# A gated graph layer: sums made already transposed, edges three steps ahead instead of five, message rows one step ahead instead of two

### Which function is being tuned?

```python
h = jnp.maximum(_layernorm(x, axis=-1), 0.0)
# gated layer, on h
xs, xd = h[src], h[dst]
att = jax.nn.sigmoid(xs @ W_att[:d] + xd @ W_att[d:] + b_att)
messages = (xs @ W_msg + b_msg) * att
aggregated = jax.ops.segment_sum(messages, dst, num_segments=num_nodes)
gi = aggregated @ W_ih.T + b_ih
gh = h @ W_hh.T + b_hh
r = jax.nn.sigmoid(i_r + h_r)          # i_*, h_*: thirds of gi and gh
z = jax.nn.sigmoid(i_z + h_z)
n = jnp.tanh(i_n + r * h_n)
h_new = (1.0 - z) * n + z * h
x = x + gamma * (h_new - mean) * rsqrt(var + 1e-5) + beta   # mean, var over all nodes
```

### Which lines change?

In the gated layer alone the lead of the edges becomes 3 steps (`LEAD_G`), rows are loaded 1 step ahead (`AHEAD_G`) and 7 edge steps are gathered ahead (`GATHERED_G`, was 9; the layer's distance between gather and first use stays). The sums matmul swaps its operands: the rows are now the stationary one and the selection matrix the moving one, so the result is the transposed sums. ScalarE writes them straight to `aT`; the transposes of `summed` and `bring_sums` go. The transposes of the nodes are issued half a step earlier, between the products of the node features and those of the sums. On ScalarE the edge ReLU is split in two parts and moved to the end of the step, and `evacuate_h` and `node_relu` move forward.

```diff
+LEAD_G, AHEAD_G, GATHERED_G = 3, 1, 7
...
                     def body(i):
                         if has(i, NODES_AHEAD):
                             load_nodes(i.plus(NODES_AHEAD))
-                        if has(i, AHEAD):
-                            load_rows(sp, s["agg"], ms, wl, i.plus(AHEAD), D)
-                        if has(i, LEAD):
-                            store_messages(sp, s["msg"], ms, i.plus(LEAD), D)
+                        if has(i, AHEAD_G):
+                            load_rows(sp, s["agg"], ms, wl, i.plus(AHEAD_G), D)
+                        if has(i, LEAD_G):
+                            store_messages(sp, s["msg"], ms, i.plus(LEAD_G), D)
                         wait_apart(sp, s["new"], i.value * 2 + 2)
...
-                            act.wait_ge(s["atr"], g)
-                        act.activation(summed, psum[:, 1, :], ACT.Copy).then_inc(s["base"], 1)
+                            act.wait_ge(s["sums"], g)
+                        act.activation(aT[:], psum[:, 1, :], ACT.Copy).then_inc(s["aT"], 1)
...
                     def body(i):
                         if i.at_least(1):
                             gates(i.plus(-1), 1)
-                        evacuate_h(i, 0)
                         evacuate_sums(i, 0)
                         if i.at_least(1):
                             candidate(i.plus(-1), 1)
-                        if has(i, LEAD + 1):
-                            edge_relu(i.plus(LEAD + 1))
-                        if has(i, LEAD):
-                            edge_sigmoid(i.plus(LEAD))
-                        if has(i, LEAD):
-                            edge_messages(i.plus(LEAD))
+                        if has(i, 1):
+                            node_relu(i.plus(1), 0)
+                        evacuate_h(i, 1)
+                        if has(i, LEAD_G):
+                            edge_sigmoid(i.plus(LEAD_G))
+                            edge_messages(i.plus(LEAD_G))
                         gates(i, 0)
-                        evacuate_h(i, 1)
                         evacuate_sums(i, 1)
                         candidate(i, 0)
+                        if has(i, LEAD_G + 1):
+                            edge_relu(i.plus(LEAD_G + 1), 0)
                         if has(i, 1):
-                            node_relu(i.plus(1), 0)
+                            evacuate_h(i.plus(1), 0)
+                        if has(i, LEAD_G + 1):
+                            edge_relu(i.plus(LEAD_G + 1), 1)
+                        if has(i, 1):
                             node_relu(i.plus(1), 1)
...
-                    def bring_sums(i, c):
-                        g, later = group(i, c)
-                        dve.wait_ge(s["atr"], g + 1)
-                        if later:
-
-                            dve.wait_ge(s["sums"], g)
-                        dve.tensor_copy(aT[:], psum[:, 0, :]).then_inc(s["aT"], 1)
-
...
+                    def half(i, c):
+                        g, later = group(i, c)
                         ready(pe, wl, sel_made, i, c)
 
-                        pe.wait_ge(s["part"], i.value + (LEAD + c) if has(i, LEAD - 1 + c) else ITERS)
-                        sums(pe, i, c, 1, None).then_inc(s["agg"], 1)
+                        pe.wait_ge(s["part"], i.value + (LEAD_G + c) if has(i, LEAD_G - 1 + c) else ITERS)
+                        for j in range(J):
+                            mm = pe.matmul(psum[:, 1, j * P:(j + 1) * P], win[:, i.phase, c * J + j, 0:D],
+                                           sel[:, c, j, :], start=True, stop=True)
+                        mm.then_inc(s["agg"], 1)
...
                         pe.matmul(psum[:, BANK_NH, :], wh[:, 2 * D:3 * D], h, start=True, stop=True)
+                        pe.matmul(psum[:, BANK_Z[c], :], wh[:, D:2 * D], h, start=True, stop=False)
                         if c == 0:
-
-                            pe.wait_ge(s["eev"], i.value + LEAD + 1 if has(i, LEAD) else ITERS)
-                        pe.wait_ge(s["base"], g + 1)
-                        for k in range(J):
-                            mm = pe.transpose(psum[:, 0, k * P:(k + 1) * P], summed[:, k * P:(k + 1) * P], ident[:])
-                        mm.then_inc(s["atr"], 1)
-                        pe.matmul(psum[:, BANK_Z[c], :], wh[:, D:2 * D], h, start=True, stop=False)
-                        if c == 0 and has(i, LEAD):
-                            edge_products(i.plus(LEAD))
+                            node_transpose(i, 1)
+                        elif has(i, 1):
+                            node_transpose(i.plus(1), 0)
                         pe.wait_ge(s["aT"], g + 1)
+                        if c == 0 and has(i, LEAD_G):
+                            edge_products(i.plus(LEAD_G))
                         pe.matmul(psum[:, BANK_R[c], :], wi[:, 0:D], aT[:], start=False, stop=True)
...
```

More of the change, by code:

```diff
@@ L1363, in gated_layer @@
                 names = ["w", "bias", "sums", "ga0", "ga1", "ga2", "ga3", "nl0", "nl1", "nl2", "nl3", "st0", "st1", "st2", "st3", "ms0", "ms1", "ms2", "ms3", "wl0", "wl1", "wl2", "wl3", "index", "eh", "etr", "eev", "emm",
-                         "dot", "att", "sig", "part", "msg", "sel0", "sel1", "nh", "ntr", "nev", "agg", "base", "atr",
+                         "dot", "att", "sig", "part", "msg", "sel0", "sel1", "nh", "ntr", "nev", "agg",
                          "aT", "gate", "t1", "t2", "n", "d", "dz", "new", "res"]
@@ L1374, in gated_layer @@
                 LAST_G = GROUPS - 1
-                summed, change = masked[:, 0, :], masked[:, 1, :]
+                change = masked[:, 1, :]
                 hd_of = [masked[:, 2 + a, :].rearrange("p (j d) -> p j d", j=J) for a in range(2)]
@@ L1399, in gather @@
                                                         ).then_inc(ga[a], 16)
-                    for e in range(GATHERED):
+                    for e in range(GATHERED_G):
                         gather(number(e))
                     def body(i):
-                        if has(i, GATHERED):
-                            gather(i.plus(GATHERED))
+                        if has(i, GATHERED_G):
+                            gather(i.plus(GATHERED_G))
                     steps(body)(pool)
@@ L1421, in sp_program @@
                         load_nodes(number(i))
-                    for e in range(LEAD):
+                    for e in range(LEAD_G):
                         store_messages(sp, s["msg"], ms, number(e), D)
-                    for i in range(AHEAD):
+                    for i in range(AHEAD_G):
                         load_rows(sp, s["agg"], ms, wl, number(i), D)
@@ L1441, in act_program, with edge_relu @@
                 def act_program(act):
-                    def edge_relu(e):
+                    def edge_relu(e, q):
                         a = e.par
-                        act.wait_ge(ga[e.phase], e.lap * 32 * J + 32 * J)
+                        if q == 0:
+                            act.wait_ge(ga[e.phase], e.lap * 32 * J + 32 * J)
                         if e.at_least(2):
-                            act.wait_ge(s["etr"], e.value - 1)
+                            if q == 0:
+                                act.wait_ge(s["etr"], e.value - 1)
                             act.wait_ge(s["dot"], e.value * 2 * J - 2 * J)
-                        for out, rows in ((hs[:, a], gxw[:, e.phase]), (hd_of[a], gdw[:, e.phase])):
-                            for k in range(J):
-                                act.activation(out[:, k, :], rows[:, k, 0:D], ACT.Relu, bias=rows[:, k, D + 1:W],
-                                               scale=rows[:, k, D:D + 1]).then_inc(s["eh"], 1)
+                        out, rows = ((hs[:, a], gxw[:, e.phase]), (hd_of[a], gdw[:, e.phase]))[q]
+                        for k in range(J):
+                            act.activation(out[:, k, :], rows[:, k, 0:D], ACT.Relu, bias=rows[:, k, D + 1:W],
+                                           scale=rows[:, k, D:D + 1]).then_inc(s["eh"], 1)
                     def edge_sigmoid(e):
@@ L1520, in act_program @@
                     act.wait_ge(s["bias"], 1)
-                    edge_relu(number(0))
-                    for e in map(number, range(LEAD)):
-                        edge_relu(e.plus(1))
+                    for q in range(2):
+                        edge_relu(number(0), q)
+                    for e in map(number, range(LEAD_G)):
+                        for q in range(2):
+                            edge_relu(e.plus(1), q)
                         edge_sigmoid(e)
@@ L1527, in act_program @@
                         node_relu(number(0), c)
+                    evacuate_h(number(0), 0)
                     def body(i):
@@ L1636, in body @@
                     def body(i):
-                        if has(i, LEAD):
-                            bring_hT(i.plus(LEAD))
+                        if has(i, LEAD_G):
+                            bring_hT(i.plus(LEAD_G))
                         if i.at_least(1):
```

(14 more changed lines are left out.)

### What did one profiled run look like?

One profiled execution on the slowest core, in us unless ns is written; L12 is line 12 of the kernel. 1 busy time (PEld: TensorE's weight loads), 2 busy tenths in 40 slices (PEclk: granted clock), 3 DMA queues, 4 the chain that ended last, 5 costly groups with the idle time before them and its releaser, 6 DMA issues. The chain is left out here.

```text
span 2809.7 us, 58988 instructions
## 1 busy us (share of the span) xinstructions
PE 2182.5 (78%) x13734; PEld 1757.9 (63%) x13734; DVE 2020.3 (72%) x4951; ACT 1736.8 (62%) x4659; POOL 1585.3 (56%) x2172
## 2 busy tenths in 40 slices
PE   1688889889859888847676663699999999998454
PEld 0588888888849888836666662355555555554343
DVE  6567778777727777648999993488888888876332
ACT  0255555555539888837666652588888888875332
POOL 0578888888765455127777755765555555400122
PEclk9999999999969999978989885799999999999555
DMA  0456655655648888746887874445444444431998
GB/s 15 110 153 176 177 172 171 177 169 169 175 117 260 263 265 267 239 147 180 248 243 240 244 232 131 120 146 151 149 142 135 150 148 142 128 125 57 372 409 331
DMA packets 495820, 522.92 MB, mean 186 GB/s; under 512 B 56056, under 2 KB 410880, under 8 KB 495680
## 3 DMA queue, kind: packets, MB, share of 16 engines
q1 hardware_dynamic: 457264, 430.58, 47.9%
q0 software_dynamic: 38416, 90.78, 12.2%
HBM read 339.91 MB, written 181.24 MB: 185 GB/s over the span
## 5 line engine op out<-in xcount | busy, mean ns | idle before, releaser
L787 PE MATMUL psum<-wide,sel 128*128 128x128 f32 x3136 | 532.9, 288 | 28.2 <-DMA wide<-rows_later 13.8
L855 POOL DMA_INDIRECT wide<-x_w,src_at x392 | 379.8, 969 | 173.1 <-issue 83.3
L787 PEld LDWEIGHTS psum<-wide,sel 128*128 128x128 f32 x3136 | 453.1, 204 | 34.9 <-DMA wide<-rows_later 18.0
L786 PE MATMUL psum<-w_all,nhT 128*128 128x128 f32 x1568 | 316.1, 284 | 122.2 <-POOL rel L768 49.4
L765 POOL TENSOR_SCALAR sel<-ids,rel_now 128x128 f32<-128x128 f32 x588 | 346.7, 604 | 31.4 <-POOL rel_now L759 20.5
L786 PEld LDWEIGHTS psum<-w_all,nhT 128*128 128x128 f32 x1568 | 242.4, 195 | 142.0 <-ACT nhT L1007 60.7
L1397 POOL DMA_INDIRECT wide<-x_w,src_at x196 | 218.9, 1117 | 84.6 <-issue 44.8
L1163 DVE TENSOR_TENSOR wide<-psum,wide 128x512 f32<-128x512 f32 x294 | 197.9, 685 | 85.9 <-PE psum L787 81.0
L855 POOL DMA_INDIRECT wide<-in_x,src_at x196 | 190.0, 969 | 86.7 <-issue 46.4
L1397 POOL DMA_INDIRECT wide<-x_w,dst_at x196 | 198.0, 1010 | 63.5 <-issue 61.7
L391 POOL DMA_DIRECT2D out_x<-wide x49 | 43.5, 888 | 320.3 <-DVE wide L383 304.7
(11 more groups left out here) (178 smaller groups left out, 5702.3 us busy)
## 6 DMA issues: line engine op xcount, KB each, us to landing
wide<-x_w SPq DMA_DIRECT2D x196, 520.0 KB, 13.7
x_w<-wide SPq DMA_DIRECT2D x147, 520.0 KB, 3.0
wide<-rows_later SPq DMA_DIRECT2D x1176, 64.0 KB
rows_later<-wide SPq DMA_DIRECT2D x147, 256.0 KB
wide<-rows_first SPq DMA_DIRECT2D x392, 64.5 KB
wide<-in_x SPq DMA_DIRECT2D x49, 512.0 KB
newT<-wide SPq DMA_DIRECT2D x49, 512.0 KB, 3.1
wide<-newT SPq DMA_DIRECT2D x49, 512.0 KB, 11.7
```

The costliest lines, as they stand in the source:

```text
L786: pe.matmul(o, nhT[:, c, j * P:(j + 1) * P], node_w, start=True, stop=False)
L787: mm = pe.matmul(o, sel[:, c, j, :], win[:, i.phase, c * J + j, 0:D], start=node_w is None, stop=True)
L855: pool.indirect_dma_start(gx_[:, e.phase, k, :], None, x_in, bass.IndirectOffsetOnAxis(src_at[:, a, k:k + 1], 0)).then_inc(ga[a], 16)
```

### How fast was the old version?

| | before |
|---|---|
| median of 3 runs | 2814.2 us |
| profiled execution | 2811.14 us, span 2809.7 us |
| granted TensorE clock, mean of the span | 0.905 |
| busy over the span: PE, DVE, ACT, POOL | 2182.5, 2020.3, 1736.8, 1585.3 us |
| window 2160 to 2240 us: PE, DVE, ACT, POOL busy | 76.99, 67.07, 65.72, 47.09 us of 80, clock 1.00 |
| first edge work of the layer's VectorE (L1575) | 1721.24 us |
| first sums matmul of the layer (L787) | 1786.65 us |
| end of the last statistics of the layer (L1624) | about 2600.1 us |
| step with edge work, step without (spans of the trace) | 16.49 us, 15.78 us |
| VectorE copy of 128x512 (L1593), bias addition (L1582) | 0.69 us, 0.69 us |
| last update of step i-1 (L1620) after the first sums of step i | starts 7.5 us, ends 8.2 us after |

### Faster or slower?

The kernel needs nearly the same time, 0.35% more.

The changed kernel takes 2822.5 us (median) against 2812.9 us before: a ratio of 1.0035, 95% interval 1.0023 to 1.0046. It is slower, by 9.6 us, where 2797 us was forecast. One of its eight executions took 7317.6 us; the ratio leaves it out, and the median without it is 2822.1 us.

A forecast was written before the change was run, and what follows sets the result against it. TensorE sets the pace before; afterwards the wait for rows bounds the step at 16.7 us. Steps +9, start -22, last steps -6, two more edge-work steps +1: -18 us, so 2797 us, range 2755 to 2824.

The forecast's parts named there:

- TensorE alone could turn a step in 14.4 to 15 us: Gated layer's steady steps: without eight transposes (0.88 us), two VectorE copies and a hop, TensorE needs about 14.4 to 15 us.
- The message products come 0.3 us earlier after the first sums: Gated layer's steady step: products 0.3 us earlier, so the newT store issues about 8.1 us after the sums, not 8.4.
- Rows loaded one step ahead become a wait: Gated layer's steady steps: next sums wait for rows, 8.1 plus 8.6 makes 16.7 us a step, 9 us lost over 45.
- The start gains 21.6 us: Start of the gated layer: two fewer edge steps, 10.8 us each, come ahead of the first sums, -21.6 us.
- The last three steps, without edges, gain 2 us each: End of the gated layer: updates not held up, rows in time, near 2 us less each, -6 us.
- The way to the other side: Gated layer's steps: rows land 0.7 us later, step 17.4 us, total 2828 us; slower as a whole got 0.21.

### Why was the prediction wrong?

The forecast was 2797 us, from 2755 to 2824, with 0.67 on faster; measured were 2822.5 us, 0.35% slower (interval 0.23% to 0.46%). The time lies within the range, the direction is the other one.

**The main cause of the measured time** is a loop of dependences that the new order of instructions closed. On TensorE the node transposes stand behind a product that waits for `t2`, the semaphore with which VectorE says that the candidate's input is made. On ScalarE the change put the copy of those transposes out of PSUM (`evacuate_h`), and two groups of ReLUs, ahead of the gates from which the next `t2` comes; before, that copy followed the gates. Round both halves that loop takes 17.28 us, and the mean step went from 16.52 to 17.30 us. Issuing the transposes ahead of the waiting product, in a kernel whose first half of the edge ReLU had been moved too (which alone gave nothing: 2823.0 us), took the time from 2823.0 to 2789.3 us, and with the leads of before from 2838.2 to 2774.1 us. In one step of that last pair the wait ahead of that product fell from 1.37 to 0.20 us. Two things stay open: no run moved the transposes without the ReLU, and no run put ScalarE's old order back alone, so that this order closed the loop is read from the code and the traces.

Point by point:

- *TensorE alone could turn a step in 14.4 to 15 us, as eight transposes go.* The work did go: busy time a step is 530.01/550 x 16.52 = 15.9 us before and 479.95/550 x 17.30 = 15.1 us after, 0.8 us less, with 0.88 forecast. But besides TensorE's work the wait for the rows, 16.7 us a step, was treated as the only limit. **This is the step that failed**: the new places of the transposes, of `evacuate_h` and of the ReLUs were read for what they remove from TensorE's waits, and the chain that they close over ScalarE, VectorE and back was not added up. Link by link it comes to 17.28 us, more than the 16.7 us that was taken for the limit.
- *The message products come 0.3 us earlier after the first sums.* They came 0.2 us later (4.46 us after the sums, 4.26 before); the product ahead of them waited for `t2`. This was the same omission, seen at one row.
- *Rows loaded one step ahead become a wait, and set a step of 16.7 us.* The mechanism exists and its size was nearly right, yet it didn't set this kernel's step. With the leads alone changed in the kernel before, the step is 16.83 us; with the loop cut and the short leads kept, it is 16.62. In the changed kernel the 0.6 us of waiting for rows at the first sums lies in the shadow of the loop, which means that the step would be as long without it: putting the rows two steps ahead again left the step at 17.3 us, and cost time only at the start (2839.3 us).
- *The start gains 21.6 us from two edge steps fewer.* It gained 26.4 us in the changed kernel and 24.3 us with the leads alone; the term held and was somewhat small. About 3 us of the 26.4 come from the rest of the change: with the leads put back the start took 88.4 us, against 91.5 in the kernel before.
- *The last three steps, without edges, gain 2 us each.* They gained 1.2 us each (15.78 to 14.58), about 2 us less in all than was summed.
- *The way to the other side was rows landing late, 17.4 us a step and 2828 us.* The step and the time came out near that, 17.30 and 2822.5 us, for another reason. Agreement with a rival's number is no evidence for its cause: the run with the leads put back refutes it.

In the sum, the steps were forecast to cost 9 us and cost about 0.78 x 45 = 35. That is 26 us, about the whole miss of 25. The other terms nearly cancel: the start gained 5 us more than forecast, the last steps 2 us less, and in the traces 5 us more lie ahead of the layer and behind its last step.

The two parts of the change don't add. The leads alone give -8.7 us, the rest alone +26.5 us, both together +9.6 us: the waits of the shorter lead are free while the longer loop runs, so together they cost 8 us less than one by one.

TensorE did not go round the waiting product. With the leads of before and the ReLU moved, one set of node transposes started at 2319.48 us, behind a product that waited until 2317.66 us and the one after it; the last thing that these transposes waited for themselves, the gate that reads their PSUM bank, had ended at 2316.67 us. Issued ahead of the waiting product, they ran ahead of it. The Trainium skill, "TensorE: Matmul & The Clock Gate", section "Step-by-step: what each phase is for", says that weight loads may be pulled ahead while the matmuls themselves stay in program order. The traces agree.

The granted clock was 1.00 from 1900 to 2450 us in both kernels, although TensorE's busy share fell from 96% to 87%, so the clock has no part in the longer steps.

### What carries over to other kernels?

When work is moved on several in-order engines at once, follow one buffer round the whole step until it comes back to the instruction where it started, add up that loop, and compare it with the busy time of the fullest engine: the step can't be shorter than the longest loop. Don't put an instruction that is ready behind one that waits if another engine needs its result to release the next such wait. Where two waits are in one step, take each away alone before blaming it; one of them can lie in the other's shadow. Idle time that only moves from one place to another (0.21 and 2.49 us became 1.75 and 0.95 here, 2.70 in both) is a sign that a loop is still closed.

### What was not expected of the hardware?

The leads of before, with the new order and sums, the node transposes moved and half of the edge ReLU moved, gave 2774.1 us, 39 us under the kernel before, where the change itself was forecast to bring 18: the same TensorE and ScalarE work took 15.94 us a step. With the lead of one step in place of two, the step also became uneven (16.0 to 17.2 us from one step to the next in the trace, where it is 15.7 to 16.1 us with two); that each landing of the rows is then seen directly is the likely reason, and not shown. Code that the diff doesn't touch, ahead of the gated layer, shifted its start by up to 7 us between kernels; what of that comes from the kernels and what from the single executions stays open.
